# Metaformer block on one core: the attention prologue in halves, and tables loaded ahead

### What is the reference?

```python
def _L0_conv_ref(x, q_w, q_b, kv_w, kv_b, ds_w, ds_b, ln_w, ln_b, proj_w, proj_b):   # x is _ln_c(x)
    q = _conv1x1(x, q_w, q_b)
    x_ds = lax.conv_general_dilated(x, ds_w, window_strides=(2, 2), padding='VALID', ...) + ds_b[None, :, None, None]
    x_ds = layer norm of x_ds over the channels, times ln_w, plus ln_b
    k, v = jnp.split(_conv1x1(x_ds, kv_w, kv_b), 2, axis=1)          # 64 keys for each image, 8 heads of 16
    attn = jax.nn.softmax(jnp.einsum('bcm,bcn->bmn', q * scale, k), axis=-1)
    out = jnp.einsum('bmn,bcn->bcm', attn, v).reshape(B, C, H, W)
    return _conv1x1(out, proj_w, proj_b)

x = x + _L0_conv_ref(_ln_c(x), ...)      # the change acts here
t = t + _L0_ffn_ref(_ln_t(t), ...)       # 16 experts, silu(x w0) * (x w1), then wo
x = x + _L1_conv_ref(_ln_c(x), ...)      # depthwise 3x3, pointwise, two batch norms
t = t + _L1_ffn_ref(_ln_t(t), ...)       # 8 experts, gelu
```

### Which lines change?

The input arrives in four transfers of two tiles instead of one, and `cols` (the packed weights) is issued from ACT's queue instead of SP's. Statistics and norm go by halves of four tiles. The copies of the transposed tiles out of PSUM write them sorted by the four phases of the stride-2 convolution (`xn_ph`), in two instructions a half, and the convolution, its bias and its transposes go by halves. A second copy in pixel order (`xn_nat`) is made for the gate product, and q is put back in pixel order when it is copied from PSUM. The keys of images 0 and 1 are made on DVE, one instruction an image; those of images 2 and 3 on ACT in eight instructions behind the first two exponentials. The values' copies and the batch norm's small operations are moved behind the first maxima. The value products stand ahead of the first score in PE's order. On POOL `xres` comes after all eight norms instead of beside them. Small activations are added on ACT, so that Sqrt, Exp, Silu and Gelu are each used once ahead of their first real use. Cut to its core (the gate of the input, `x_gate`, becomes a function and is otherwise the same):

```diff
+        xn_nat = sb("xn_nat", [P, NTOK])
+        xn_ph = xnT[:].rearrange("c (f s n) -> c f s n", f=2, s=4)
...
+        def by_phase(pixels):
+            view = pixels.rearrange("c (r i v j) -> c i j r v", i=2, v=WW // 2, j=2)
+            return [view[:, i] for i in range(2)]
+        def phases(groups):
+            view = groups.rearrange("c (i j) (r v) -> c i j r v", i=2, v=WW // 2)
+            return [view[:, i] for i in range(2)]
...
-            sp.dma_start(xin[:, :, 0:C], x_tok).then_inc(x_in, 16)
-            sp.dma_start(col[:, 0:NCOL], cols).then_inc(cols_in, 16)
+            for q, tiles in enumerate(PARTS):
+                sp.dma_start(xin[:, tiles, 0:C], x_tok[:, tiles, :]).then_inc(x_in[q], 16)
...
-            pool.wait_ge(cols_in, 16)
-            nc.gpsimd.tensor_scalar(qb4[:], c_("q_b"), float(HD) ** -0.5, None, ALU.mult).then_inc(consts, 1)
-            nc.gpsimd.tensor_scalar(proj_b_all[:], ident[:], 0.0, c_("proj_b"), ALU.mult, ALU.add).then_inc(bias_made, 1)
-            pool.wait_ge(x_in, 16)
-            pool.wait_ge(rows_in, 16)
-            nc.gpsimd.tensor_tensor(xres[:, :, 0:C], xin[:, :, 0:C], row_b[:, 1, :].unsqueeze(1).broadcast_to([P, NT, C]), ALU.add).then_inc(xres_done, 1)
...
+            pool.wait_ge(cols_in, 16)
+            nc.gpsimd.tensor_scalar(qb4[:], c_("q_b"), float(HD) ** -0.5, None, ALU.mult).then_inc(consts, 1)
+            nc.gpsimd.tensor_scalar(proj_b_all[:], ident[:], 0.0, c_("proj_b"), ALU.mult, ALU.add).then_inc(bias_made, 1)
+            pool.wait_ge(xn_done, NT)
+            for q in range(len(PARTS)):
+                pool.wait_ge(x_in[q], 16)
+            pool.wait_ge(rows_in, 16)
+            nc.gpsimd.tensor_tensor(xres[:, :, 0:C], xin[:, :, 0:C], row_b[:, 1, :].unsqueeze(1).broadcast_to([P, NT, C]), ALU.add).then_inc(xres_done, 1)
...
             def ln_std(n):
                 t, e = lns[n]
                 act.wait_ge(var_done, n + 1)
-                nc.scalar.activation((std_ds if n == 1 else std)[:, 0:t], mv[:, 0:t, 1], ACT.Sqrt, bias=eps_t[:, e:e + 1]).then_inc(std_done, 1)
-            act.wait_ge(consts, 3)
+                nc.scalar.activation((std_ds if n == 2 else std)[:, t], mv[:, t, 1], ACT.Sqrt, bias=eps_t[:, e:e + 1]).then_inc(std_done, 1)
+            act.wait_ge(consts, 2)
+            nc.scalar.activation(warm[:, 0:1], eps_t[:, 1:2], ACT.Sqrt)
+            act.dma_start(col[:, 0:NCOL], cols).then_inc(cols_in, 16)
+            ln_std(0)
+            ln_std(1)
             act.wait_ge(cols_in, 16)
             nc.scalar.activation(bn_s[:], c_("bn_v"), ACT.Sqrt, bias=eps_t[:, 1:2]).then_inc(bnv_std, 1)
-            ln_std(0)
             act.wait_ge(w_gate_mm, 1)
             nc.scalar.copy(w_gate[:], bank[2][:, 0:E0 + E1]).then_inc(w_gate_done, 1)
             nc.scalar.copy(ident_wr[:, P:P + E1], bank[2][:, E0:E0 + E1]).then_inc(w_gate_done, 1)
             act.wait_ge(xn_tr, 1)
-            nc.scalar.copy(xnT[:, 0:512], bank[0][:]).then_inc(xnT_lo, 1)
+            for to, pixels in zip(phases(xn_ph[:, 0]), by_phase(bank[0][:])):
+                nc.scalar.copy(to, pixels).then_inc(xnT_lo, 1)
             act.wait_ge(proj_g_mm, 1)
...
+            for hf in range(2):
+                if hf == 1:
+                    act.wait_ge(xnT_hi, 2)
+                nc.scalar.copy(xn_nat[:, hf * 512:(hf + 1) * 512], bank[hf][:]).then_inc(xn_nat_done, 1)
+            ln_std(2)
+            act.wait_ge(consts, 3)
             for hf in range(2):
                 act.wait_ge(q_mm, hf + 1)
-                nc.scalar.activation(qT[:, hf * 512:(hf + 1) * 512], bank[2 + hf][:], ACT.Identity, bias=qb4[:, 0:1],
-                                     scale=float(HD) ** -0.5).then_inc(q_done, 1)
+                for pixels, q in zip(by_phase(qT[:, hf * 512:(hf + 1) * 512]), phases(bank[2 + hf][:].rearrange("c (s n) -> c s n", s=4))):
+                    nc.scalar.activation(pixels, q, ACT.Identity, bias=qb4[:, 0:1], scale=float(HD) ** -0.5).then_inc(q_done, 1)
+            act.wait_ge(ds_tr, 2)
+            nc.scalar.activation(dsT[:, 2:4, :, :], bank[7][:, 0:2 * NKEY].rearrange("c (b k) -> c b k", b=2).unsqueeze(2).broadcast_to([P, 2, 2, NKEY]),
+                                 ACT.Identity, bias=c_("ln_b"), scale=c_("ln_w")).then_inc(dsT_b_done, 1)
+            nc.scalar.activation(warm[:, 1:2], eps_t[:, 1:2], ACT.Exp)
             act.wait_ge(kb_done, 1)
-            act.wait_ge(k_mm, 1)
-            for h in range(ACT_HEADS):
-                nc.scalar.activation(keys[:, :, h, :], bank[0][:, 0:BATCH * NKEY].rearrange("c (b k) -> c b k", b=BATCH), ACT.Identity,
-                                     bias=masked_kb[:, h:h + 1], scale=headmask[:, h:h + 1]).then_inc(keys_done, 1)
+            act.wait_ge(k_b_mm, 1)
+            def late_keys(heads):
+                for h in heads:
+                    nc.scalar.activation(keys[:, 2:4, h, :], bank[7][:, 0:2 * NKEY].rearrange("c (b k) -> c b k", b=2), ACT.Identity,
+                                         bias=masked_kb[:, h:h + 1], scale=headmask[:, h:h + 1]).then_inc(keys_b_done, 1)
             for i in range(NT + 4):
                 if i < NT:
...
                     if i >= 2:
                         act.wait_ge(p_tr, i - 1)
                     nc.scalar.activation(probs[:, i % 2, :], shifted[:, i % 2, :], ACT.Exp).then_inc(s_exp, 1)
+                    if i < 2:
+                        late_keys(range(4 * i, 4 * i + 4))
...
+            nc.scalar.activation(warm[:, 2:3], eps_t[:, 1:2], ACT.Silu)
...
+            nc.scalar.activation(warm[:, 3:4], eps_t[:, 1:2], ACT.Sqrt)
...
+            nc.scalar.activation(warm[:, 2:3], eps_t[:, 1:2], ACT.Gelu)
...
+            for q, tiles in enumerate(PARTS):
+                dve.wait_ge(x_in[q], 16)
+                for t in range(tiles.start, tiles.stop):
+                    step(nc.vector.bn_stats(stats[:, t, :], xin[:, t, 0:C]))
+                if q % 2 == 1:
+                    settle()
+                    aggregate(range(tiles.stop - 4, tiles.stop))
+            for hf in range(2):
+                tiles = range(4 * hf, 4 * hf + 4)
+                dve.wait_ge(std_done, hf + 1)
+                link(nc.vector.reciprocal(rstd[:, tiles.start:tiles.stop], std[:, tiles.start:tiles.stop]))
+                for t in tiles:
+                    nc.vector.tensor_scalar(xn[:, t, :], xin[:, t, 0:C], mv[:, t, 0:1], rstd[:, t:t + 1], ALU.subtract, ALU.mult).then_inc(xn_done, 1)
             dve.wait_ge(mask_made, 1)
             dve.wait_ge(cols_in, 16)
             nc.vector.tensor_scalar(masked_kb[:], headmask[:], c_("k_b"), None, ALU.mult).then_inc(kb_done, 1)
             dve.wait_ge(xn_tr, 2)
-            nc.vector.tensor_copy(xnT[:, 512:1024], bank[1][:]).then_inc(xnT_hi, 1)
-            dve.wait_ge(rows_in, 16)
-            dve.wait_ge(ds_mm, 1)
-            nc.vector.tensor_scalar_add(ds_in[:].rearrange("c u n -> c (u n)"), bank[4][:, 0:BATCH * NKEY], c_("ds_b")).then_inc(ds_copy, 1)
-            dve.wait_ge(ds_tok, 1)
-            for t in range(2):
-                row_stats(t, bank[5][:, t * P:(t + 1) * P])
-            layernorm(1, 2, lambda t: bank[5][:, t * P:(t + 1) * P], lambda t: ds_n[:, t, :], dsn_done)
+            for to, pixels in zip(phases(xn_ph[:, 1]), by_phase(bank[1][:])):
+                nc.vector.tensor_copy(to, pixels).then_inc(xnT_hi, 1)
+            for u in range(2):
+                dve.wait_ge(ds_mm, u + 1)
+                nc.vector.tensor_scalar_add(ds_in[:, u, :], bank[(4, 7)[u]][:, 0:2 * NKEY], c_("ds_b")).then_inc(ds_copy, 1)
+            for u in range(2):
+                dve.wait_ge(ds_tok, u + 1)
+                step(nc.vector.bn_stats(stats[:, u, :], bank[5 + u][:, 0:P]))
+            layernorm(2, 2, lambda t: bank[5 + t][:, 0:P], lambda t: ds_n[:, t, :], dsn_done)
+            a = COLS["dw_b"][0]
+            dve.wait_ge(bnv_std, 1)
+            step(nc.vector.tensor_tensor(bn_bias[:], col[:, a:a + 2], c_("bn_m"), ALU.subtract))
+            step(nc.vector.reciprocal(bn_t[:], bn_s[:]))
             dve.wait_ge(ds_tr, 1)
-            for hh in range(2):
-                ins = nc.vector.tensor_scalar(dsT[:, :, hh, :], bank[6][:, 0:BATCH * NKEY].rearrange("c (b k) -> c b k", b=BATCH),
-                                              c_("ln_w"), c_("ln_b"), ALU.mult, ALU.add)
-            ins.then_inc(dsT_done, 1)
+            nc.vector.tensor_scalar(dsT[:, 0:2, :, :], bank[4][:, 0:2 * NKEY].rearrange("c (b k) -> c b k", b=2).unsqueeze(2).broadcast_to([P, 2, 2, NKEY]),
+                                    c_("ln_w"), c_("ln_b"), ALU.mult, ALU.add).then_inc(dsT_done, 1)
+            def early_keys(b):
+                nc.vector.scalar_tensor_tensor(out=keys[:, b, :, :], in0=bank[6][:, b * NKEY:(b + 1) * NKEY].unsqueeze(1).broadcast_to([P, HEADS, NKEY]),
+                                               scalar=c_("k_b"), in1=headmask[:].unsqueeze(2).broadcast_to([P, HEADS, NKEY]),
```

(152 more changed lines are left out.)

1 line of the change is left out of this document (removed).

### What does the profiler show before the change?

The page is one execution under the profiler, slowest core; times in us unless marked ns, Lnnn a source line. Parts: engine busy times, 40 slices in busy tenths (PEclk is TensorE's granted clock), DMA queues, the critical chain, the costliest instruction groups (busy, mean ns, idle before and its releaser), DMA issues.

```text
span 231.2 us, 4086 instructions
## 1 busy us (share of the span) xinstructions
PE 163.9 (71%) x1130; PEld 137.3 (59%) x1130; DVE 127.1 (55%) x485; ACT 83.8 (36%) x223; POOL 76.6 (33%) x104
## 2 busy tenths in 40 slices
PE   0157769984277999999930599940679999999900
PEld 0143438872134999999820268620338999989900
DVE  1873776878970444555433999599911223411345
ACT  0311534453704444322220052404416556665500
POOL 4692000000047760057673000000277715555600
PEclk9999999997557999999985599985579999999975
DMA  5890000000229776678116000000287655640152
GB/s 202 334 415 9 0 1 3 0 0 1 70 46 330 220 237 202 187 219 246 63 45 187 6 4 0 0 0 0 91 246 262 198 165 159 179 131 26 45 184 100
DMA packets 16916, 27.83 MB, mean 120 GB/s; under 512 B 2424, under 2 KB 8320, under 8 KB 16384
## 3 DMA queue, kind: packets, MB, share of 16 engines
q1 hardware_dynamic: 14848, 23.38, 31.5%
q0 software_dynamic: 2048, 4.20, 5.7%
HBM read 23.90 MB, written 3.67 MB: 119 GB/s over the span
## 4 chain that ended last, share of the span: by engine, by line
PE 53%; DVE 23%; DMA 10%; issue 6%; ACT 3%; POOL 3%; DVEq 0%; SPq 0%; POOLq 0%; ACTq 0%
PE bank L945 20%; PE bank L960 14%; DMA xblk<-tokens,slot_tok 4%; PE bank L982 3%; PE bank L875 3%; DMA ysel<-answers 2%; DVE stats L502 2%; DVE work L642 2%; PE bank L898 2%; DMA col<-cols 2%; DMA answers<-ysort,slot_pair 2%; DVE ysel L722 2%; DVE xn L519 2%; POOL xblk L360 2%; PE bank L844 2%
## 5 line engine op out<-in xcount | busy, mean ns | idle before, releaser
L360 POOL DMA_INDIRECT xblk<-tokens,slot_tok x32 | 30.6, 956 | 98.3 <-DVE slot_tok L649 89.2
L945 PE MATMUL bank<-xT,wcur 128*128 x432 | 58.2, 278 | 1.0 <-issue 1.0
L945 PEld LDWEIGHTS bank<-xT,wcur 128*128 128x128 f32 x432 | 52.9, 193 | 1.7 <-issue 1.4
L365 POOL DMA_INDIRECT answers<-ysort,slot_pair x32 | 31.1, 970 | 37.8 <-DVE ysort L687 36.5
L477 ACT ACTIVATE hidT<-bank,b_sb 128x128 f32<-128x128 f32 x92 | 26.3, 368 | 16.2 <-PE bank L960 16.1
L708 DVE TENSOR_TENSOR hidT<-act_in,bank 128x256 f32<-128x256 f32 x31 | 13.1, 421 | 27.5 <-PE bank L960 20.9
L687 DVE SCALAR_TENSOR_TENSOR ysort<-bank,mine,ysort 128x128 f32 x54 | 18.8, 348 | 15.1 <-PE bank L960 14.5
L960 PE MATMUL bank<-w_sb,hidT 128*128 x184 | 24.1, 275 | 0.0
L960 PEld LDWEIGHTS bank<-w_sb,hidT 128*128 128x128 f32 x184 | 22.3, 192 | 0.0
L440 ACT ACTIVATE act_in<-bank 128x256 f32<-128x256 f32 x31 | 11.9, 384 | 25.1 <-PE bank L945 25.1
L818 PE MATMUL bank<-xnT,ident_wr 128*128 128x512 f32 x12 | 11.3, 1097 | 11.7 <-DVE xin L722 11.7
(11 more groups left out here) (199 smaller groups left out, 264.4 us busy)
## 6 DMA issues: line engine op xcount, KB each, us to landing
wcur<-w SPq DMA_DIRECT2D x54, 256.0 KB, 3.3
wo_sb<-wo SPq DMA_DIRECT2D x2, 1024.0 KB, 8.8
w_sb<-w SPq DMA_DIRECT2D x2, 1024.0 KB
ysel<-answers SPq DMA_DIRECT2D x8, 256.0 KB, 3.5
tokens<-xn SPq DMA_DIRECT2D x4, 256.0 KB, 2.3
col<-cols SPq DMA_DIRECT2D x1, 600.5 KB, 5.0
xin<-x_tok SPq DMA_DIRECT2D x1, 512.0 KB, 4.2
xblk<-tokens,slot_tok POOLq DMA_INDIRECT x32, 3.7
```

Source lines behind the costliest of these rows:

```text
L360: pool.indirect_dma_start(xblk[:, j, :], None, tokens[m], bass.IndirectOffsetOnAxis(ap=slot_tok[:, j:j + 1], axis=0)).then_inc(blk_in[j], 16)
L365: pool.indirect_dma_start(answers[m], bass.IndirectOffsetOnAxis(ap=slot_pair[:, j:j + 1], axis=0), ysort[:, j, :], None).then_inc(y_out[m] ...
L945: ins = mm(bank[2 + b % 2][:, c * P:(c + 1) * P], wcur[:, b % WSLOTS, c * P:(c + 1) * P], xT[:, bass.ds(at, 1), :], start=True, stop=True)
```

### How fast was the old version?

| | us |
|---|---|
| median of 3 runs | 241.09 |
| lowest, highest | 234.61, 246.34 |
| profiled execution, its own time | 233.22 |
| its span | 231.2 |
| granted clock of TensorE, mean | 0.877 |
| busy in the span: PE, DVE, ACT, POOL | 163.9, 127.1, 83.8, 76.6 |

### What was predicted before the run?

Up to the first score the kernel was taken as one chain of dependent steps, no engine full. Terms -7.2 - 1 + 1.5 - 1 = -7.7 us gave 233.4 from the median, 226.9 from the lowest; forecast 231.5, range 226 to 238.

### What happened to the run time?

New time over old: 0.973, so faster.

| | before, us | changed, us |
|---|---|---|
| median of 20 runs each | 238.12 | 232.81 |
| lowest, highest | 233.85, 246.34 | 227.11, 235.35 |
| profiled execution, its span | 231.2 | 231.1 |

The changed kernel takes 0.973 of the time before, 95% interval 0.9675 to 0.9785. The two profiled executions have equal spans: the trace after is one in which TensorE's clock stood at half in a stretch where the trace before shows it full, and the two are therefore compared stretch by stretch.

What follows compares the result with a forecast made beforehand.

Steps and rivals of the forecast that it cites:

- The norms: Before the first score: with xres behind them, eight norms take 2.8 us instead of 6.47, 3.7 us less.
- The table and the input in parts: At the start: Sqrt table loads while input travels, some 0.8 us; tiles in halves start statistics about 1 us sooner.
- The convolution by halves: Before the first score: the convolution's first half starts before the second half is transposed, 1.5 us less.
- Second norm and keys: Before the first score: keys per image from 1.95 us to about 0.8, 1.2 less; value products and second copies add about 1.
- The first maximum: In the attention pipeline: the first maximum no longer waits for values and batch norm, 1 us less.
- The late keys: In the attention pipeline: eight key instructions on ACT between the first exponentials and the copies behind them give back 1.5 us.
- The Gelu table: In the second experts: the table load of 1.28 us, waited for there before, 1 us less.
- The strongest way to no gain: Late cols holds PE's first transposes, POOL's work stretches DVE's copies and convolution's norm, late keys stall the fill: 240 us.

### Why the prediction held, and which of its steps did not

The measured time, 232.81 us, lies in the range of 226 to 238 given and 1.3 us above the 231.5 forecast. The main cause of the gain is that the chain up to the first score of attention is 8.0 us shorter, 20.13 against 28.16 us. Its largest part is that GpSimd no longer works beside the eight norms on DVE, which take 2.23 us instead of 6.47; done alone this was worth 3.1 us at the first score, and taken back in part it cost 2.8. Part of the gain is given back in the attention pipeline, where TensorE's clock falls.

That the forecast came so close is in part luck. The sum was 7.7 us less and the medians differ by 5.3; the forecast started from a kernel before at about 239 us, between two of its three times, where 20 executions gave 238.12. Within the sum, errors of both signs cancelled: the start and the convolution gave 2.0 us less than forecast and the Gelu table 0.7 less, the second norm and the keys 2.4 more.

- **The norms, forecast 3.7 us less.** Right in size: 6.47 us became 2.23. With GpSimd's addition of the bias row to the input moved behind the norms and nothing else changed in the kernel before, the norms took 2.14 us, the convolution started 4.3 us sooner and the first score came 3.1 us sooner. Put back beside the norms in the changed kernel, with TensorE's clock kept full by products that nobody reads, the addition and the clearing behind it cost 2.8 us at the first score and at the routing; the medians, on two chips, were 229.9 and 226.3 us, and the ratios to the kernel before on the same chip 0.981 and 0.969. The step was wrong in its reason: the prediction laid the slow norms on the addition of 2.34 us, which ends at 10.75 us. The trace of the kernel before shows one norm of 2.49 us that ends 0.37 us after the addition, and the slowest, of 2.81 us, which starts only at 11.66 and ends with a chain of constants and a clearing at 14.39 us. The change had taken both away: it makes the constants earlier and the addition and the clearing later.
- **The table and the input in parts, forecast 1.8 us less.** Mis-sized: the first norm starts at 8.21 instead of 8.63 us, 0.4 us. The first part of the input landed at 4.08 us, but the second only at 6.04, where the whole had landed at 5.07. And the first half did not go ahead of the second: its deviations were ready at 7.27 us, but in DVE's order the statistics of the second half, up to 8.11 us, stand ahead of the first norm.
- **The convolution by halves, forecast 1.5 us less.** It gave 0.9 (from the end of the transposes to the end of the convolution, 4.6 us before, 3.8 after). The overlap that was forecast did not occur: all eight transposes and the small gate products stand ahead of it in PE's order up to 11.76 us, when both halves were almost there.
- **Second norm and keys, forecast 1.2 less and 1.0 added, so 0.2 less.** Mis-sized the other way, 2.6 us less, the largest error of the sum. The work between the convolution and the copy of the normed rows takes 0.8 us less, which was not counted, and from there to the first score 1.8 us less (4.27 us before, 2.46 after), with the value products in it. Together the front gave 8.0 us where 7.2 were forecast.
- **The first maximum, forecast 1 us less.** Right, 1.1 us: it follows the first score by 0.9 us instead of 2.04.
- **The late keys, forecast 1.5 us more.** At full clock, from the first maximum to the routing, it takes 26.0 us before and 28.1 in the changed kernel with three unread products in PE's idle time: 2.1 us more. How much of it is the keys alone no run separates; PE waited for them up to 26.56 us.
- **The clock, not in the sum.** This is the step that was missing. In both traces of the change the granted clock is 0.50, 1.2 GHz instead of 2.4, from about 28 to 38 us, behind the first steps of the attention pipeline, in which PE idles for 1.4 and 1.8 us between short bursts. That stretch costs some 5 us (from first maximum to routing 33.1 us, against 28.1 with the gaps filled). With three useless products of 512 columns in the two gaps the clock stayed at 1.00 and all four executions took 225.7 to 227.2 us, while four of the change ran from 226.4 to 232.1. So in the changed kernel PE's idle time there is what lets the clock fall, as far as the one trace and the four times show. It does not make it fall each time: the kernel before kept 1.00 in its trace behind a gap of 2.2 us (30.1 to 32.3), and with the addition alone moved the same gap (27.1 to 29.3) was followed by 0.50 up to 50 us. That the late keys are to blame is not shown, as with all keys made first the clock fell too, at 0.66 from 24 to 28 us, and the median stayed at 232.0. The Trainium skill, "TensorE: Matmul & The Clock Gate", Part 1, says that the gate is set by how busy PE has been recently; the traces of the changed kernel agree, 1.00 with the gaps filled and 0.50 without.
- **The Gelu table, forecast 1 us less.** Mis-sized: the load of 1.28 us left the chain of the second experts, but from the first gather's issue to the last scatter's issue there are 52.53 us before and 52.23 in the changed kernel at full clock, 0.3 us less. There the gather that held the start landed at 166.7 us, 7.3 us after the issue of the first; before, the one that held it landed 5.1 us after the first issue, at 171.2 us, and then the table was loaded.
- **The strongest way to no gain** happened in one part of three, the late keys that stall PE in the attention pipeline's first steps. The other two did not: the packed weights landed at 5.72 us, sooner than the 6.58 of before, and xres and the clearings beside the copies out of PSUM stretched none of them (the second half's copy took 0.76 us in two parts, 0.69 in one before).

In the changed kernel with PE's gaps filled the terms make -7.4 (its first score is at 20.76 us, as its convolution took 3.62 us and not 3.10) - 1.1 + 2.1 - 0.3 = -6.7 us, and the span is 224.0 against 231.2 us, 7.2 less; the other 0.5 us lie in two stretches of 0.3 and 0.2, between the routing and the second gathers and behind the last scatter. The measured medians differ by 5.3 us; between the two stand the executions in which the clock fell. Longer executions with a lower clock occur in the kernel before too: of eight measured together, five with a mean clock of 0.848 to 0.857 took 237.8 to 241.6 us and three with 0.870 to 0.877 took 233.0 to 234.8. Where in the kernel the clock fell in those five no trace shows, and filling one of its gaps (235.4 against 234.3 us, on a chip where it spread little) did not settle it.

### What carries over to other kernels?

Look at the longest of a group of equal DVE instructions, not at the mean, and lay it beside the GpSimd rows: the norms that stood beside GpSimd's work held 4 us of this kernel, and in the kernel before one wait on GpSimd gave them back. When work is cut finer to start a pipeline sooner, count what TensorE does while the pipeline fills: here gaps of 1.4 and 1.8 us were followed by half the clock over the next 10 us, which cost some 5 us, more than the 2.1 us of the finer cut itself. Where the gaps could not be closed, products that nobody reads held the clock here, and nothing measurable was lost by them where they fit into the gaps. And look at the order on each engine: the halves bought little at the start, since DVE took the statistics of both before it normed the first.

### What did the runs show of the hardware?

- A norm on DVE that reads and writes SBUF, about 0.34 us alone, could stand still beside GpSimd: 3.48 us from 8.86 to 12.34 us, across an addition and a clearing back to back, and 2.81 us from 11.66 to 14.47 across ten index constants and clearings, which read nothing. The Trainium skill, "SBUF — State Buffer", section "SBUF: two separate sides", calls the port pair shared by the two an exclusive lock held for the whole instruction. The traces agree on the block in these cases, and show that it can last across several GpSimd instructions that follow one another.
- It was not so beside each GpSimd instruction. Between those two blocks, from 10.75 to 11.74 us, three norms took 0.33 to 0.43 us beside two small clearings, a select and index constants, and, with the addition put back beside the norms of the changed kernel, four norms from 12.39 us took 0.34 to 0.41 us beside GpSimd's multiplications of 128x128 (`diag`), which do read SBUF. What decides between the two is not shown.
- Norms on DVE that read from PSUM were not held by GpSimd: 402 and 410 ns for the two of the second norm, beside the clearing of `ysort` (1.79 us from 16.61) in the changed kernel and with GpSimd at rest in the kernel before.
- Four transfers of an input did not land in even steps: 4.08 us for the first quarter and 6.04 for the second, beside some 600 KB of weights from another queue, against 5.07 for the whole in one.
- The half clock came behind PE gaps of 1.4 and 1.8 us with work between them, in the same program that in other executions ran 5 us quicker.
- A clock printed as 1.00 in the early stretches does not say that TensorE worked at full speed there. In the changed kernel with the gaps filled the 16 convolution products of 128 columns took 3.62 us, 0.23 us each, and the eight value products of the same width soon after took 0.89 us, 0.11 each; both stretches are printed as 1.00. In the kernel before the eight convolution products of 256 columns took 3.75 us, as long per column.
